# Order of the first stage and of the shared expert: epsilon as a bias, GpSimd held back, seven sums on GpSimd

## The diff under test

Epsilon is no longer added by an instruction of VectorE: `Sqrt` on ScalarE takes it as its bias, and the semaphores count the aggregated moments instead. On VectorE the first half's scales and normalised queries come ahead of all three first products. GpSimd makes its two first skip additions and then waits for these products. ScalarE's queue issues the second part of x ahead of the skip weights; the diagonals are made in groups of 2, 2 and 12 heads. GpSimd does the sum of step 2 as well, and its list is reordered. The logits, the low part of the rows (`stage_lo`), the choice of the top four, Silu and the shared expert's matmuls are moved in the lists. The renamed semaphores are left out below.

```diff
         mv = sb("mv", [P, B, 2])
-        ve, sd, rq, nbq = (sb(n, [P, B]) for n in ("ve", "sd", "rq", "nbq"))
+        sd, rq, nbq = (sb(n, [P, B]) for n in ("sd", "rq", "nbq"))
+        eps = sb("eps", [P, 2])
         toep = sb("toep", [P, NHEAD, L])
...
         mv2 = sb("mv2", [P, B, 2])
-        rv_in = sb("rv_in", [P, 2, QB])
         rv_sd = sb("rv_sd", [P, 2, QB])
...
         PAIRS = LAST // 2
-        on_pool = (4, 6, 8, 10, 12, 14)
+        on_pool = (2, 4, 6, 8, 10, 12, 14)
         by_pool = lambda w: sum(u < w for u in on_pool)
...
             add_skip(1)
+            pool.wait_ge(kv0_ready, 3)
             for hc in range(1, HC):
...
             pool.wait_ge(skip_added, HC + 1)
+            sum_units(2)
+            sum_units(4)
             pairs(1, 0, (0, 1, 2))
-            sum_units(4)
+            sum_units(6)
             pairs(1, 1, (0, 1, 2))
-            sum_units(6)
+            sum_units(8)
             pairs(1, 2, (0, 1, 2))
-            pairs(1, 3, (0,))
-            sum_units(8)
-            pairs(1, 3, (1, 2))
+            sum_units(10)
+            pairs(1, 3, (0, 1, 2))
             low_part(0)
-            sum_units(10)
             low_part(1)
+            sum_units(12)
             low_part(2)
             low_part(3)
-            sum_units(12)
+            sum_units(14)
             count_choices(0)
-            sum_units(14)
             scale_rows(0)
...
             A = nc.scalar.activation
+            act.dma_start(x_sb[:, GB:QB], x[:, GB:QB]).then_inc(in_x[1], 16)
             act.dma_start(skip_sb[:], skip).then_inc(in_skip, 16)
-            act.dma_start(x_sb[:, GB:QB], x[:, GB:QB]).then_inc(in_x[1], 16)
             bc = lambda ap, n: bass.AP(tensor=ap.tensor, offset=ap.offset, ap=[[0, P], [1, n]])
...
 
-            def diagonal(hc):
-                for h in range(QH * hc, QH * (hc + 1)):
+            def diagonal(heads):
+                for h in heads:
                     A(diag[:, h], ident[:], ACT.Copy, scale=skip_sb[:, h:h + 1]).then_inc(diag_ready, 1)
...
                 gs = slice(QB * g, QB * (g + 1))
-                act.wait_ge(ve_ready, g + 1)
-                A(sd[:, gs], ve[:, gs], ACT.Sqrt).then_inc(sd_ready, 1)
+                act.wait_ge(mv_ready, QB * (g + 1))
+                A(sd[:, gs], mv[:, gs, 1], ACT.Sqrt, bias=eps[:, 0:1]).then_inc(sd_ready, 1)
 
...
             def roots(g):
-                act.wait_ge(rv_ask, 2 * (g + 1))
-                A(rv_sd[:], rv_in[:], ACT.Sqrt).then_inc(rv_got, 1)
+                gs = slice(QB * g, QB * (g + 1))
+                act.wait_ge(mv2_ready, QB * (g + 1))
+                A(rv_sd[:, 1], mv2[:, gs, 1], ACT.Sqrt, bias=eps[:, 1:2], scale=1.0 + EPS_RMS).then_inc(rv_got, 1)
+                A(rv_sd[:, 0], mv2[:, gs, 1], ACT.Sqrt, bias=eps[:, 0:1]).then_inc(rv_got, 1)
 
...
 
-            act.wait_ge(dve_step, 1)
+            act.wait_ge(dve_step, 3)
             A(primed[:, 1:2], primed[:, 0:1], ACT.Sqrt)
...
             act.wait_ge(in_skip, 16)
-            diagonal(0)
             root(0)
+            diagonal(range(0, 2))
             normalise(0)
-            diagonal(1)
+            diagonal(range(2, QH))
             transposed_out(0)
-            diagonal(2)
-            diagonal(3)
+            diagonal(range(QH, NHEAD))
             root(1)
...
             A(wr[:, :, E], wsg[:], ACT.Copy).then_inc(wr_ready, 1)
+            A(primed[:, 1:2], primed[:, 0:1], ACT.Sqrt)
 
...
             base(0)
+            sh_silu(0)
             choice_numbers(0)
             ranks_out()
-            sh_silu(0)
             sh_silu(1)
...
             step(V.memset(primed[:], 1.0))
+            step(V.memset(eps[:, 0:1], EPS_LN))
+            step(V.memset(eps[:, 1:2], EPS_LN * EPS_RMS))
 
...
                 for b in range(gs.start, gs.stop):
-                    step(V.bn_aggr(mv[:, b], stats[:, b]))
-                settle()
-                V.tensor_scalar(ve[:, gs], mv[:, gs, 1], EPS_LN, None, ALU.add).then_inc(ve_ready, 1)
+                    V.bn_aggr(mv[:, b], stats[:, b]).then_inc(mv_ready, 1)
 
...
                 dve.wait_ge(sd_ready, g + 1)
+                dve.wait_ge(mv_ready, QB * (g + 1))
                 step(V.reciprocal(rq[:, gs], sd[:, gs]))
...
                 for b in range(gs.start, gs.stop):
-                    step(V.bn_aggr(mv2[:, b], stats2[:, b]))
-                settle()
-                V.tensor_scalar(rv_in[:, 0], mv2[:, gs, 1], EPS_LN, None, ALU.add).then_inc(rv_ask, 1)
-                V.tensor_scalar(rv_in[:, 1], mv2[:, gs, 1], 1.0 + EPS_RMS, EPS_LN * EPS_RMS, ALU.mult, ALU.add).then_inc(rv_ask, 1)
+                    V.bn_aggr(mv2[:, b], stats2[:, b]).then_inc(mv2_ready, 1)
 
...
                 gs = slice(QB * g, QB * (g + 1))
-                dve.wait_ge(rv_got, g + 1)
+                dve.wait_ge(rv_got, 2 * (g + 1))
+                dve.wait_ge(mv2_ready, QB * (g + 1))
                 if g:
...
                                        op1=ALU.mult).then_inc(norm_ready, 1)
+
+            def gains(g):
+                gs = slice(QB * g, QB * (g + 1))
                 step(V.tensor_scalar(b_gain[:], rv[:, 0], tanh_g[:, 1:2], None, ALU.mult))
...
             q_ask(0)
+            q_scales(0)
+            normalise()
             dve.wait_ge(in_ctx[0], 16)
             product(V, 0, 0, 0, kv0_ready)
-            q_scales(0)
-            normalise()
             product(V, 0, 0, 1, kv0_ready)
...
                         out_ask(0)
-                    if k == 5:
+                    if k == 3:
+                        gains(0)
+                    if k == 6:
                         stage_lo(0)
+                    if k == 7:
                         choose(0)
-                    if k == 7:
-                        sh_mul(0)
             units_sum(PAIRS - 1)
 
-            sh_mul(1)
+            sh_mul(0)
             add_out(2)
...
             out_ask(1)
+            sh_mul(1)
             norms(1)
+            gains(1)
             place(0)
+            choose(1)
             sh_mul(2)
-            choose(1)
+            place(1)
             sh_mul(3)
-            place(1)
             slot_rows()
...
                         rows_T(1)
+                    if k == 6:
                         logits(0)
-                    if k == 6:
-                        sh_gu(0, (0,))
-            sh_gu(0, (1,))
-
+
+            sh_gu(0)
+            sh_gu(1, (0,))
             ranks(0)
-            sh_gu(1)
             out_T(2)
             out_T(3)
+            sh_gu(1, (1,))
             sh_gu(2)
-            sh_gu(3)
+            sh_dn(0)
             rows_T(2)
             rows_T(3)
-            sh_dn(0)
+            sh_dn(1)
             logits(1)
-            sh_dn(1)
+            sh_gu(3)
+            ranks(1)
+            sh_dn(2)
             sh_gu(4, (0,))
-            ranks(1)
+            slot_rows(0)
             sh_gu(4, (1,))
-            sh_dn(2)
-            slot_rows(0)
-            sh_gu(5, (0,))
+            sh_dn(3)
             slot_rows(1)
-            sh_gu(5, (1,))
-            sh_dn(3)
+            sh_gu(5)
             sh_dn(4)
```

More of the change, by code:

```diff
@@ L153, in build @@
             "pool_step consts tanh_ready wr_ready split_hi split_lo")
-        dve_step, ve_ready, sd_ready, rq_ready, q_ready, q_ready_dve, t_in, t_out, t_out_dve, diag_ready, skip_added = sems(
-            "dve_step ve_ready sd_ready rq_ready q_ready q_ready_dve t_in t_out t_out_dve diag_ready skip_added")
+        dve_step, mv_ready, sd_ready, rq_ready, q_ready, q_ready_dve, t_in, t_out, t_out_dve, diag_ready, skip_added = sems(
+            "dve_step mv_ready sd_ready rq_ready q_ready q_ready_dve t_in t_out t_out_dve diag_ready skip_added")
         kv_ready, kv0_ready, unit_done, unit_read, oT_ready, oT_shared, halved, oT_out, x1_ready = sems(
             "kv_ready kv0_ready unit_done unit_read oT_ready oT_shared halved oT_out x1_ready")
-        rv_ask, rv_got, norm_ready, gain_ready, z_ready, base_ready, xnT_out, xnT_ready, logits_done, arg_ready, ex_ready, half_ready = sems(
-            "rv_ask rv_got norm_ready gain_ready z_ready base_ready xnT_out xnT_ready logits_done arg_ready ex_ready half_ready")
+        mv2_ready, rv_got, norm_ready, gain_ready, z_ready, base_ready, xnT_out, xnT_ready, logits_done, arg_ready, ex_ready, half_ready = sems(
+            "mv2_ready rv_got norm_ready gain_ready z_ready base_ready xnT_out xnT_ready logits_done arg_ready ex_ready half_ready")
         chosen_ready, rank_done, tok_hot_ready, k_hot_ready, slot_hot_ready, rows_done, rows_ready, scaled = sems(
```

## The computation

```python
# D = skip weights, 16 heads of 8; ctx is both k and v
kv = einsum('bhil,bhjl->bijhl', ctx, ctx)
y = causal_conv(kv, ssm_kernel) + kv * D            # by FFT in the reference
attn = einsum('bijhl,bhil->bjhl', y, layernorm(x))
x = x + tanh(g_xattn) * attn
h = layernorm(x)                                    # input of the experts
xn = w_norm * h * rsqrt(mean(h * h) + 1e-6)
logits = xn @ w_router                              # 32 experts, top 4 of the softmax
routed = sum over the 4 of weight * (silu(xn @ w_gate[e]) * (xn @ w_up[e])) @ w_down[e]   # at most 128 tokens an expert
shared = sigmoid(xn @ w_shared_gate) * (silu(xn @ sw_gate) * (xn @ sw_up)) @ sw_down
x = x + tanh(g_ffn) * (h + routed + shared)
```

## Baseline

| | us |
|---|---|
| median of 3 runs | 216.47 |
| lowest, highest | 215.91, 218.03 |
| profiled execution, its own time | 217.51 |
| profiled execution, span of the core | 215.3 |
| VectorE busy | 119.9 |
| GpSimd busy | 125.3 |
| TensorE busy | 187.7 |

### One profiled run, no edit

How to read it: one execution, slowest core, us unless ns; L and a number is a source line. 1 busy time by engine, 2 the same in 40 slices (tenths; PEclk the granted TensorE clock), 3 DMA queues, 4 the chain that set the end, 5 groups by cost and what they waited for, 6 DMA issues and landing times.

```text
span 215.3 us, 2959 instructions
## 1 busy us (share of the span) xinstructions
PE 187.7 (87%) x900; PEld 144.1 (67%) x900; DVE 119.9 (56%) x303; ACT 81.0 (38%) x190; POOL 125.3 (58%) x137
## 2 busy tenths in 40 slices
PE   0049769995799799999999999999999998999991
PEld 0036547663587588878777777777777775888870
DVE  1592997999757597963334222323222233038885
ACT  4270075300652738510445444444334442811110
POOL 3499907999967408127777777777777543300000
PEclk9999979999669999999999999999999999999998
DMA  5999999300089970303359999989963211199602
GB/s 126 346 391 383 292 364 377 119 3 2 2 252 329 270 253 2 100 0 97 109 163 322 300 309 310 297 289 302 299 199 101 71 42 52 63 301 348 228 0 97
DMA packets 21261, 42.57 MB, mean 198 GB/s; under 512 B 3078, under 2 KB 14283, under 8 KB 21248
## 3 DMA queue, kind: packets, MB, share of 16 engines
q1 hardware_dynamic: 17600, 34.05, 47.4%
q0 software_dynamic: 3072, 8.08, 12.1%
q10 hardware_dynamic: 576, 0.27, 0.8%
HBM read 32.22 MB, written 10.49 MB: 198 GB/s over the span
## 4 chain that ended last, share of the span: by engine, by line
PE 72%; DVE 18%; DMA 3%; issue 2%; ACT 2%; DVEq 0%; ACTq 0%
PE banks L1069 18%; PE banks L1090 13%; PE banks L989 11%; PE banks L1002 8%; PE banks L911 7%; PE banks L1057 4%; PE banks L912 3%; PE banks L1081 3%; DMA x_sb<-in_x 3%; DVE oT L623 3%; DVE prod L615 2%; PE banks L942 2%; DVE kv L262 2%; DVE prod L613 1%; DVE x_sb L860 1%
## 5 line engine op out<-in xcount | busy, mean ns | idle before, releaser
L350 POOL DMA_INDIRECT y_scratch<-toep,row_to x32 | 32.2, 1007 | 17.2 <-ACT toep L494 12.0
L345 POOL DMA_INDIRECT toep<-z_scratch,row_of x32 | 31.9, 996 | 15.3 <-issue 8.2
L911 PE MATMUL banks<-kv,toep 128*128 128x384 f32 x64 | 30.9, 569 | 6.6 <-DVE prod L615 5.4
L765 DVE TENSOR_TENSOR act_u<-act_g,banks 128x176 f32<-128x176 f32 x32 | 10.8, 338 | 41.0 <-ACT act_g L488 41.0
L1069 PE MATMUL banks<-wgu,xeT 128*128 128x352 f32 x80 | 27.0, 460 | 0.0
L1002 PE MATMUL banks<-sdn,sa 128*128 128x256 f32 (+1 forms) x96 | 22.7, 382 | 0.0
L262 POOL TENSOR_TENSOR kv<-ctxT 128x512 f32<-128x512 f32 x21 | 21.8, 1064 | 0.1
L1090 PE MATMUL banks<-wdn,toep 88*128 88x256 f32 x80 | 20.9, 383 | 1.0 <-DVE toep L771 1.0
L912 PEld LDWEIGHTS banks<-kv,toep 128*128 128x128 f32 x64 | 14.1, 221 | 10.7 <-issue 4.1
L494 ACT ACTIVATE toep<-banks 128x256 f32<-128x256 f32 x32 | 12.3, 383 | 23.8 <-PE banks L1090 16.2
L771 DVE COPY toep<-banks 88x256 f32<-88x256 f32 x32 | 13.5, 421 | 13.7 <-PE banks L1081 13.7
(11 more groups left out here) (122 smaller groups left out, 326.6 us busy)
## 6 DMA issues: line engine op xcount, KB each, us to landing
wgu<-in_w_gate_up SPq DMA_DIRECT2D x10, 704.0 KB
kv<-in_w_gate_up SPq DMA_DIRECT2D x6, 704.0 KB
y_scratch<-xnT SPq DMA_DIRECT2D x1, 4096.0 KB, 24.0
kv<-y_scratch SPq DMA_DIRECT2D x8, 512.0 KB, 7.3
wdn<-in_L_ffn_w_down SPq DMA_DIRECT2D x10, 352.0 KB
kv<-in_L_ffn_w_down SPq DMA_DIRECT2D x6, 352.0 KB
toep<-in_L_xattn_ssm_kernel SPq DMA_DIRECT2D x3, 512.0 KB, 8.9
z_scratch<-z SPq DMA_DIRECT2D x2, 512.0 KB, 4.6
```

Source lines behind the costliest of these rows:

```text
L345: nc.gpsimd.indirect_dma_start(xe[:, e % RX], None, z_dram, bass.IndirectOffsetOnAxis(ap=row_of[:, e:e + 1], axis=0)).then_inc(in_xe[e % R ...
L350: nc.gpsimd.indirect_dma_start(y_dram, bass.IndirectOffsetOnAxis(ap=row_to[:, e:e + 1], axis=0), ye[:, e % RY], None, bounds_check=TOPK * ...
L765: V.tensor_tensor(act_u[:, e % 2], act_g[:, e % 2], bank[e % 2][:, F:2 * F], ALU.mult).then_inc(a_ready, 1)
L911: T.matmul(o, toep[:, h, 0:P], pairs, start=True, stop=False)
```

## Expected

VectorE was taken to bound the kernel up to about 53 us, a nearly full TensorE from 53 to 102 us. Terms 2.8 + 0.96 + 0.91 + 0.5 + 1.5 + 1.0 - 0.5 = 7.2 us gave 209.2 us, range 205.5 to 213.5 us.

## Timing with the edit

The edit saved 2.9% of the run time.

| | before | after |
|---|---|---|
| median, us (10 runs each) | 217.33 | 210.47 |
| lowest, highest, us | 213.51, 218.03 | 207.56, 211.20 |
| profiled execution: its own time; its span, us | 217.51; 215.3 | 212.07; 210.2 |
| VectorE, GpSimd, TensorE busy, us | 119.9, 125.3, 187.7 | 117.4, 125.9, 185.7 |

The change makes the kernel faster: the ratio is 0.971 with a 95% interval of 0.962 to 0.980, and the medians differ by 6.9 us.

What follows compares the result with a forecast made beforehand.

Steps and rivals of the forecast that it cites:

- The start: Work ahead of the first unit: less disturbance by GpSimd, no epsilon instruction, earlier x, limited by TensorE; 2.8 us gained.
- The prediction's view of a slow VectorE: At the start, with GpSimd beside it, VectorE takes 2.14 us for two normalisations and 3.13 us for two products.
- the later half of x is issued 0.4 us sooner: At the start, part of the 2.8 us gain, which the transposes and TensorE's slow first products limit.
- Holding GpSimd back: At the start, GpSimd then disturbs only through two early additions; normalisations and products estimated at 1.0 and 1.3 us.
- The two epsilon instructions: In the middle, VectorE's second epsilon instruction goes, 0.96 us, and the one ahead of the norms, 0.91 us.
- The seventh sum: One more sum on GpSimd saves VectorE 1.2 us; about 0.5 us counts, as VectorE waits for TensorE soon after.
- The later lists and the clock: Later stretch: reordered work gains 1.5 us, TensorE's clock 1.0 us, and late GpSimd gives back about 0.5 us.
- The gap of 1.18 us ahead of the logits: TensorE's wait ahead of the first logits, filled by products of the last heads; part of the 1.5 us.
- the bound up to 53 us: Up to about 53 us VectorE bounds the kernel and TensorE waits for it.
- strongest way to the other side: Late GpSimd delivers products of heads 4 to 15 and split weights late; TensorE idles, its clock falls longer: 218.5 us.
- The forecast's 1.0 us for the clock: Shorter TensorE idle, 2.35 us before the stretch of lower granted clock, may keep the clock up for part of it.
- The product taken as undisturbed: At the start, the product without GpSimd beside it took 0.59 us, set against 3.13 us for two products.

## Afterwards

### Why the prediction was right, and where its terms were wrong

The forecast was 209.2 us, in a range of 205.5 to 213.5 us; the kernel takes 210.47 us, 6.9 us less than before, where the terms summed to 7.2 us. The main cause is the start: with it put back as before, 4.2 of the 6.9 us are gone. That the gain came within 0.3 us of the sum is luck, since its terms were off in both directions. In the two traces the lead over the kernel before is 4.14 us when VectorE reads the first unit, 5.1 to 5.3 us from unit 8 to unit 20 (behind the seventh sum), 6.08 us at unit 22 (behind the second epsilon instruction), and 6.29 us at the first expert. (VectorE reads TensorE's results in 16 steps of two units; a unit is two heads, and step k reads units 2k and 2k+1.)

- **The start was taken as 2.8 us, and is the main cause with about 4.2 us.** With the whole start of before put back into the changed kernel it took 214.7 us, 4.2 us more than the changed one; in the traces the first unit is read 4.14 us sooner (15.73 us for 19.87 us), and TensorE's first matmuls went at the same paces in both. The prediction's view of a slow VectorE was right: two normalisations took 2.14 us beside GpSimd's products and 0.74 us ahead of them. The step that failed is "the later half of x is issued 0.4 us sooner", taken as 0.4 us sooner to land. Issued at 1.17 us, behind the skip weights and beside the transfers of context and Toeplitz matrices, it let VectorE go on at 7.63 us, 6.4 us after its issue; issued at 0.73 us it landed after 4.7 us, and all four statistics ran through from 5.18 us. That one exchange of two lines, made alone in the kernel before, gave 213.8 us, 3.5 us less.
- **Holding GpSimd back until VectorE's three first products are made was to be the means, and with the later half of x issued early it is not.** The changed kernel without the hold took 209.95 us, no more than with it (210.47 us). GpSimd's second addition waits for its diagonals anyway, so its products begin at 10.8 us without the hold and at 11.55 us with it, while VectorE's first products end at 11.4 to 11.5 us. The parts of the start are no terms to be added: with this half of x issued behind the skip weights again ("x late") the changed kernel took 211.5 us, 1.0 us more with ranges that overlap, though the same exchange gave 3.5 us in the kernel before. Either the early x or the new order with the hold moves VectorE's work out from beside GpSimd's products, and the second cure finds little left. With x late, the order and the hold were not tried apart.
- **The two epsilon instructions were taken as 0.96 us and 0.91 us; about 1 us of the sum arrived.** Each of them, on 128x4 elements, was long because it waited for GpSimd, not because of its work: the first ended at 27.08 us and the second at 51.60 us, within 0.03 us of the end of the GpSimd instruction beside it, and the like of the first took 0.17 us where GpSimd was idle. When they were gone the next small ones waited instead. Behind the first, a scale of the second half took 1.13 us (0.16 us before), and the lead was 5.13 us at unit 4 but 4.18 us at unit 6, no more than at the first unit. Behind the second, three instructions took 1.00, 1.08 and 0.97 us; but unit 22 had been read by then, 1 us further ahead than unit 20 (6.08 us for 5.08 us), and TensorE's next products hung on that read and began 6.10 us sooner. VectorE's own lead at unit 24 was only 3.97 us. No run has this change alone.
- **The seventh sum was taken as 0.5 us, and is worth about 1.** With six sums the stretch from the first unit to the first expert takes 1.3 us more, and the kernel 211.5 us, 1.0 us more, with ranges that overlap. The forecast counted VectorE's later wait for TensorE as a loss; that wait came (1.40 us at 32 us of the span), but the kernel before has one of 1.26 us in the same step, so the lead stays: from step 3 to step 4 VectorE gained 1.1 us on the kernel before (4.18 us ahead, then 5.31 us), and kept all but 0.2 us of it.
- **The later lists and the clock were taken as 1.5 + 1.0 - 0.5 = 2.0 us, and are worth almost nothing net.** With the old later lists put back the kernel took 210.2 us. The gap of 1.18 us ahead of the logits is filled, as forecast, and unit 28 is read 11.0 us sooner. But the prediction had VectorE as the bound up to 53 us, and the changed kernel fills GpSimd: it is busy 24.02 of the 25 us from 28 us on (18.79 us before), and has six sums ahead of its last low parts where it had four. One of these parts took 2.66 us in place of 1.67 us while VectorE split the rows beside it. TensorE waits 2.63 us for them, and its granted clock falls to 0.68 in the 5 us from 58 us on. The low part itself ended at 59.98 us, 1.1 us later than before, in a kernel that was 4 to 6 us ahead elsewhere. The prediction had this as 0.5 us and as its strongest way to the other side; it was real, and it ate what the lists gained: with x late and the same lists the clock stayed up in the trace, and the same stretch took 1.4 us less. The forecast's 1.0 us for the clock came in part, and not through the lists: the fall from 53 us on (granted clock 0.66 before, in the 5 us from 53 us) is gone in the changed kernel and also with the old later lists; TensorE's idle time of 2.35 us ahead of it, for VectorE's read of unit 22, is down to 0.16 us. So is one from 30 us on (0.61 from 29 to 33 us before, 1.00 now), which the prediction did not name. What either alone is worth was not measured.

The sum for the start does not follow from its own terms: 1.1 us for the normalisations, 1.8 us for two products, 0.27 us and 0.4 us make 3.6 us, and the 0.8 us taken off for TensorE have no row. The product taken as undisturbed (0.59 us) ran beside GpSimd's second addition, which took 1.21 us where the first took 0.72 us; there GpSimd was the one that waited.

On the slow neighbours the Trainium skill says in "SBUF — State Buffer", section "Who interferes with whom": VectorE and GpSimd share one pair of ports, and an instruction that has it holds it for its whole length, while one of the other engine that needs it is blocked. The trace agrees: small instructions took 0.91 to 1.13 us beside one of GpSimd's (1.04 to 1.67 us long) and ended within 0.03 us of its end, and the first epsilon instruction took 0.17 us with GpSimd idle.

What stays open: why the second part of x lands about 2 us sooner when it is issued 0.4 us sooner. The times from issue to landing are 6.4 us and 4.7 us for this part, 3.6 us and 4.4 us for the first part of x, 3.8 us and 5.4 us for the 8 KB of skip weights, so what one gains the others in part pay. That they share the engines with transfers issued in between is argued from this, not shown.

### What to carry to other kernels

Look at what the first instruction of a chain waits for before counting the instructions in it: here a transfer's place in its queue was worth more than all instructions removed, since it decided whether VectorE's first work ran before GpSimd's or beside it. A small instruction of 0.9 us beside GpSimd was a wait here, and taking it away moved the wait to the next small one (0.16 us became 1.13 us) while the time beside GpSimd stayed. Two changes that cure the same overlap do not add, so price each with the other in place and without it; and when lists are moved on four engines, check the engine that is to supply the last operand, and whether it has any idle time left: GpSimd waited for nothing from 28 to 62 us.

### What the runs showed of the hardware

- TensorE's matmuls of 384 columns come to full speed at a time after their start that differs much between executions. In pairs they took 1.62 us, 1.49 us and then 0.81 us. The transposes began at 9.09 us and the pace of 0.81 us at 15.53 us in the changed kernel; with x late they began at 10.79 us and the pace was there at 14.72 us. The column of the granted clock says 1.00 in that stretch of both, so the durations show this and the column does not. The two paces stand in a ratio of two, like the two levels of 1.2 and 2.4 GHz. The Trainium skill ("TensorE: Matmul & The Clock Gate", "What's actually happening") says that throttled is the default state, that activity releases it, and that the point differs from run to run; the traces, of different kernels here, agree.
- This is one way in which a start that is 1.5 us later costs 0.16 us in one trace, and why one trace each of two kernels did not settle 1 us here; the six-sum kernel, with the same start as the changed one, read its first unit at 14.18 us, the changed one at 15.73 us.
- One later fall of the granted clock to half cost 1.4 us: with the same lists, TensorE took 35.7 us from the shared expert's first matmul to the first expert where the clock fell behind an idle time of 2.63 us, and 34.2 us where it stayed up behind an idle time of 2.65 us. Whether it fell there differed between executions of like kernels.
